# The down-projection weight loads of a selective-scan and ternary-FFN layer, moved from SyncE's DMA queue to GpSimd's

**Profile.** One profiled execution on the slowest core, in us unless ns is written; L12 is line 12 of the kernel. 1 busy time (PEld: TensorE's weight loads), 2 busy tenths in 40 slices (PEclk: granted clock), 3 DMA queues, 4 the chain that ended last, 5 costly groups with the idle time before them and its releaser, 6 DMA issues.

```text
span 3816.5 us, 25501 instructions; the slowest of 8 cores (3773.7 to 3816.5 us)
## 1 busy us (share of the span) xinstructions
PE 1292.1 (34%) x5260; PEld 532.7 (14%) x5260; DVE 1502.3 (39%) x2048; ACT 1435.5 (38%) x2046; POOL 301.9 (8%) x479
## 2 busy tenths in 40 slices
PE   1121111110002223135725522735516526429463
PEld 0000000000000001012312101312203212104221
DVE  0004646739950001100478952477122666021500
ACT  2653445433336565573323333223042322132201
POOL 0001212213320000000112210000000000000000
PEclk9975555555555556556856656866668856659666
DMA  4052212010024251144301110310112201104011
GB/s 71 0 176 78 99 66 99 12 33 0 0 72 148 78 169 51 52 147 133 109 12 39 39 44 22 103 41 28 50 44 86 80 1 50 44 28 144 23 50 50
DMA packets 121338, 245.36 MB, mean 64 GB/s; under 512 B 6113, under 2 KB 71906, under 8 KB 117090
## 3 DMA queue, kind: packets, MB, share of 16 engines
q1 hardware_dynamic: 110178, 209.91, 16.7%
q0 software_dynamic: 11008, 33.82, 3.7%
HBM read 218.80 MB, written 33.55 MB: 66 GB/s over the span
## 4 chain that ended last, share of the span: by engine, by line
DVE 26%; PE 23%; ACT 19%; DMA 15%; issue 11%; POOL 4%; DVEq 1%; ACTq 1%; POOLq 0%; SPq 0%
DVE s_sig L291 11%; PE pD L1055 8%; PE pG L928 4%; PE pU L936 4%; DMA s_td<-tdT 4%; DVE s_ytmp L315 4%; DVE s_sig L298 4%; POOL s_state L265 4%; PE ptD L1014 2%; ACT s_h L1021 2%; DVE s_qs L963 2%; DMA tgT<-wg_stage 2%; PE pW L726 2%; DMA tdT<-wdn_stage 1%; DMA tuT<-wu_stage 1%
## 5 line engine op out<-in xcount | busy, mean ns | idle before, releaser
L284 ACT ACTIVATE s_abar<-s_dyq,s_nega 128x512 f32<-128x512 bf16 x512 | 369.4, 722 | 632.1 <-DVE s_sig L291 487.0
L291 DVE TENSOR_TENSOR_SCAN s_sig<-s_abar,s_state,s_lnf 128x512 bf16<-128x512 f32 x384 | 492.9, 1283 | 103.5 <-ACT s_abar L284 63.9
L1055 PE MATMUL pD<-s_td,s_h 128*128 128x512 bf16 x1024 | 393.7, 570 | 220.9 <-DMA s_td<-tdT 217.4
L928 PE MATMUL pG<-s_tg,s_dyq 128*128 128x512 bf16 x1024 | 397.5, 388 | 108.4 <-DVE s_h L958 83.6
L936 PE MATMUL pU<-s_tu,s_dyq 128*128 128x512 bf16 x1024 | 396.7, 387 | 0.0
L315 DVE SCALAR_TENSOR_TENSOR s_ytmp<-s_sig,s_bprm,s_ytmp 128x512 bf16<-128x512 bf16 x448 | 336.5, 751 | 47.8 <-DVE s_sig L291 0.9
L265 POOL TENSOR_TENSOR s_state<-s_sig,s_onesp 128x1 bf16<-128x1 bf16 x384 | 248.3, 647 | 853.5 <-DVE s_sig L291 552.8
L958 DVE TENSOR_TENSOR s_h<-s_gtmp,pU 128x512 bf16<-128x512 bf16 x128 | 88.1, 688 | 509.7 <-ACT s_gtmp L950 509.7
L950 ACT ACTIVATE s_gtmp<-pG,s_r1g 128x512 bf16<-128x512 f32 x128 | 88.0, 687 | 342.7 <-PE pU L936 192.4
L1055 PEld LDWEIGHTS pD<-s_td,s_h 128*128 128x128 bf16 x1024 | 135.6, 137 | 478.1 <-issue 465.1
L648 PE MATMUL pdA<-s_lnf,s_w 128*128 128x512 bf16 x256 | 97.8, 555 | 282.4 <-ACT spA L665 242.6
(11 more groups left out here) (170 smaller groups left out, 1722.4 us busy)
## 6 DMA issues: line engine op xcount, KB each, us to landing
wg_b<-wg SPq DMA_DIRECT2D x32, 1024.0 KB, 6.1
wu_b<-wu SPq DMA_DIRECT2D x32, 1024.0 KB, 5.5
wdn_b<-wdn SPq DMA_DIRECT2D x32, 1024.0 KB, 5.5
s_tg<-tgT SPq DMA_DIRECT2D x64, 512.0 KB, 4.1
s_tu<-tuT SPq DMA_DIRECT2D x64, 512.0 KB, 5.5
s_td<-tdT SPq DMA_DIRECT2D x64, 512.0 KB, 3.7
tgT<-wg_stage POOLq DMA_DIRECT2D x16, 512.0 KB, 4.0
tuT<-wu_stage POOLq DMA_DIRECT2D x16, 512.0 KB, 3.8
```

The costliest lines, as they stand in the source:

```text
L284: lambda h, d=dc, n_=n, p=pa: h.activation(out=s_abar[:, p, :], in_=delta_view[:, d, t0:t0 + QT], func=AF.Exp, scale=s_nega[:, d, n_:n_ + 1]),
L291: lambda h, d=dc, c_=col, p=pa, s=ps: h.tensor_tensor_scan(s_sig[:, s, :], s_abar[:, p, :], lnT_view[:, d, t0:t0 + QT], s_state[:, c_:c_ + 1],
L928: h.matmul(pGs[c_][:], q1T_view[:, k, t_ * 128:(t_ + 1) * 128], s_tg[:, wp, k4_, :], start=(k == 0), stop=(k == KC - 1)),
L1055: lambda h, c_=c, k=kc, p=par, s_=sub, f=hf: h.matmul(pDs[c_][:, f * 512:(f + 1) * 512], q2T_view[:, c_, k, :], s_td[:, p, s_, f * 512:(f ...
```

**Old kernel.**

| what | value |
|---|---|
| time, median of 3 runs | 3806.11 us (3805.41 to 3811.4) |
| the profiled execution's own time | 3817.99 us |
| its span, on the slowest core (core 2) | 3816.5 us |
| TensorE matmuls busy | 1292.1 us (34%) |
| VectorE busy | 1502.3 us (39%) |
| ScalarE busy | 1435.5 us (38%) |
| GpSimd busy | 301.9 us (8%) |
| DMA queues: hardware (SyncE's) / software (GpSimd's) | 209.91 MB / 33.82 MB |
| chain that ended last: DVE / PE / ACT / DMA / issue | 26% / 23% / 19% / 15% / 11% |

**Task.**

```python
# attention part
delta = softplus(einsum('btd,ed->bte', x, Wd) + bd)
a_pos = softplus(a_log) + 0.0001
def step(state, inp):
    x_t, delta_t = inp
    dt = delta_t[:, :, None]
    state = exp(-dt * a_pos[None]) * state + dt * b_param[None] * x_t[:, :, None]
    return (state, state.sum(-1))
# y = the scan over time;  out = einsum('btd,ed->bte', y, Wo) + bo
# feed-forward part: activations quantised to 8 bits per token, weights to -1, 0, 1
def _bitlinear(x, w):
    return einsum('bsi,oi->bso', _act_quant(x), _weight_quant(w))
def ffn(x):
    return _bitlinear(silu(_bitlinear(x, w_gate)) * _bitlinear(x, w_up), w_down)
# layer
x = x + layernorm(attn(layernorm(x)))
x = x + layernorm(ffn(layernorm(x)))
```

**Change tried.** The two places that load s_td, the first two blocks of a group and the fourteen that follow, issue their DMA from GpSimd in place of SyncE. Sizes, addresses, semaphores and waits are the same.

```diff
@@ -1027,7 +1027,7 @@
                 td_tok = {}
                 for q in range(2):
                     w_dma = [prev_t_dn] if g > 0 else []
-                    sch.dma("sync", f"td{q}",
+                    sch.dma("gpsimd", f"td{q}",
                             lambda h, q_=q: h.dma_start(out=s_td[:, q_, :, :],
                                                         in_=tdT_v[:, q_, :, :]),
                             waits=w_dma)
@@ -1040,7 +1040,7 @@
                     for q in range(KI // 2):
                         par = q % 2
                         if q >= 2:
-                            sch.dma("sync", f"td{par}",
+                            sch.dma("gpsimd", f"td{par}",
                                     lambda h, q_=q, p=par: h.dma_start(
                                         out=s_td[:, p, :, :], in_=tdT_v[:, q_, :, :]),
                                     waits=[ST("tensor")])
```

**After the run.** Slower: a run takes 4.5% more time than it did.

The changed kernel takes 3980.23 us (3975.32 to 3981.59, 8 runs) against 3808.76 us (3804.48 to 3814.13, 8 runs) for the kernel before: a ratio of 1.0447, 95% interval 1.0436 to 1.0458, or 171.5 us more. All eight cores are longer (3964.8 to 3984.7 us in the profiled execution), though not by the same amount: core 2, the slowest, by 168.2 us, core 3 by 193.9 us (3776.5 to 3970.4). The mean granted TensorE clock over the whole is nearly the same (0.645 after, 0.640 before, on core 2). Rows are those of the slowest core of their execution unless another is named.

The account below looks back on a forecast made before the run. The prediction took group 0's late down projection, behind GpSimd's state copies, and the open load waits of 56 steps to set the added time: 3806 + 166 + 34 = 4006 us, range 3970 to 4045.

Parts of the forecast that it names:

- The first term of the sum: Group 0's down projection: first two loads wait behind the last scan-state copy on GpSimd, so pD reading slips about 166 us.
- the second: Loads of s_td between steps: each costs 0.3 to 1 us more from GpSimd, likely 0.6, over 56 steps: 34 us.
- That all of it is on the path: Down projection steps: blocks from the third on are requested only after the preceding step ends, so all 56 waits count.
- The strongest way not to be slower: Copies do not hold back the first loads and GpSimd's land as early as SyncE's: 3806 us; same 0.02, faster 0.01.

**Why the prediction was right.**

The time was forecast at 4006 us with a range of 3970 to 4045, and 3980.23 us was measured: inside the range, and 171.5 us slower where 197 to 200 were forecast. The first term of the sum, 166 us for the late start of group 0, held; the second, 34 us for dearer loads, did not show in the slowest core, for a reason that the forecast did not have. The range held all the same, because its low end allowed loads that cost nothing more: in this term its width was right, and the reasoning was not. The main cause is queue order. GpSimd carries out its instructions in the order in which they were added to it, and group 0's first two loads of the down weights were added behind 96 copies of scan states, the last of which runs at 2239.09 us. The 256 down matmuls, 153 us that had run beneath the scans on VectorE, therefore ran after them. With these two loads alone on GpSimd the kernel lost 161.8 us; with all of group 0's loads there, 166.4 us; with all loads on GpSimd but the copies on ScalarE, only 13.6 us, although the scans still ran at the same time as the loads. So it is the copies ahead of the loads in GpSimd's order that cost the time, and not the scans on VectorE.

- *The matmuls of group 0 start near 2243.6 us, and ScalarE's reading of their sums slips by about 166 us.* Right: they start at 2243.99 us, and the reading slips from 2230.37 to 2398.62 us, by 168.25 us. The spans of the two profiled executions differ by 168.2 us, so nothing later changed the lag of this core by more than about 3 us net.

- *In groups 1 to 3 no state is written, so nothing holds the queue.* Right: in the changed kernel the first matmuls of these groups wait 0.89 us for ScalarE and not for a load. With only the 48 loads of these groups moved, the kernel took 3819.39 us against 3812.2, a ratio of 1.0020 (1.0010 to 1.0029).

- *A load costs 0.3 to 1 us more from GpSimd, 0.6 as the likely value, on 56 steps: 34 us.* This is the term that was mis-sized, and in two opposite ways. The wait itself grew by more than 0.6: from 3.88 to 4.80 us on average, which is within the 0.3 to 1 us but above the likely value. In one step of each kernel, about 0.5 us of it is that GpSimd starts the load later after the last matmul (0.54 us against 0.07), and about 0.5 that the next matmul comes later after the start of the load (4.18 us against 3.64). The Trainium skill, page "DMA: Bandwidth & Descriptors", section "Latency and other measured facts", gives about 600 ns to the first byte for a hardware-generated DMA and about 1 us for GpSimd's, a difference of 0.4 us; the trace's 4.18 less 3.64 us, measured to the next matmul and not to the first byte, agrees roughly, and the later start comes on top of it.

- *That all of it is on the path.* Here the sum failed, for the slowest core. The sum took the sixteen matmuls of a step as a fixed 6.4 us. They shrank to about 5.5 us, because the granted clock over a group rose from 0.67 to between 0.71 and 0.76, and the step grew only from 10.21 to 10.35 us on average. On 56 steps that is about 7 us and not 52. That it is the wait and not the queue was shown on SyncE: with 0.86 us of delay ahead of each request, the last group's matmuls fell from 6.36 to 5.44 us and its step stayed at 10.2 us, at a granted clock of 0.78. With 3.9 us of delay the matmuls took 5.79 us and the step grew by 3.4 us: the return does not go on with the wait.

- *What that leaves out.* The return was full only on cores whose groups had been slow. In the profile of the kernel before, core 3 ran its last three groups in 141 to 144 us, where core 2 took 152 to 153. With the 48 loads of these groups moved, core 3 took 152 to 153 us for each of them too. Over all executions its span grew by 35 us, that of cores 1, 5 and 7 by 37, 30 and 16, and that of cores 0, 2, 4 and 6 by less than 4. So on cores 1, 3 and 5 the forecast's price, 25 us for the 42 awaited loads of these groups, was paid in full and more. They had been about 28 us shorter than cores 0, 2, 4 and 6, so the time of the slowest core hid it.

- *The strongest way not to be slower: the copies do not hold the loads.* It did not come; the last copy begins at 2239.09 us, and the first load at 2239.73, directly behind it.

The clock in the trace has two levels in these stretches, 0.50 (1.2 GHz) and 1.00 (2.4 GHz). In the step read before, it rose about 0.9 us before the sixteen matmuls ended, so most of them ran at the lower level; in the step read after, it rose about 1.6 us before their end and stayed up through the next wait, into the next matmuls. The Trainium skill, page "TensorE: Matmul & The Clock Gate", Part 1, names these two states, the lower after idleness and the higher after sustained matmuls. The trace agrees on both levels. What sets the moment in a step at which it rises was not settled: on the slowest core 0.9 us of wait moved it in the matmuls' favour, groups with waits of 5.1 us gained less than one with 4.75, and why core 3 had the shorter steps to begin with stays open.

**What to carry to other kernels.**

Before a DMA is moved to another engine's queue, list what stands ahead of it in that engine's stream and when the last of it runs: two loads behind 96 small copies cost 162 us, while the 48 loads with nothing ahead of them cost 7 on the slowest core. The stretch that counts is the one in which the awaited work was hidden beneath something, since a late start lays it bare in full. Where short bursts of matmuls alternate with waits, a price per wait times the number of waits can overstate the cost, as it did here on the slowest core, since the clock may return part of it. And a change that costs little on the slowest core may cost more on the others: read the span of every core, since those with time to spare can pay a price that the metric does not show.

**What the runs showed of the hardware.**

- A wait that became 0.9 us longer between bursts of sixteen matmuls cost almost nothing on some cores: waits of 3.8 and 4.7 us in the same stretch, with no scan beside them, gave groups of 151.0 and 151.2 us, with matmuls busy 97.65 and 85.84 us at a granted clock of 0.68 and 0.75. On core 5 of the same two runs the group went from 140.8 to 154.0 us.
- A load of 512 KB from GpSimd occupied it for 0.72 us, less than the 0.885 us of its store of the same size, and in the step read started 0.54 us after the matmul that it waits for, where SyncE's started after 0.07 us.
- GpSimd's state copy, a 128x1 operation, took mostly 0.70 us beneath the scans and 0.19 us at its shortest; a 128x1 operation in the group without scans took 0.19 us, and three in a row with their waits 0.86 us.
